# Projection stage of a DeltaNet mixer written out three buffers deep, with squares and score halves on ScalarE and inverse roots as a power on GpSimd

**Profile.** The page is one execution under the profiler, slowest core; times in us unless marked ns, Lnnn a source line. Parts: engine busy times, 40 slices in busy tenths (PEclk is TensorE's granted clock), DMA queues, the critical chain, the costliest instruction groups (busy, mean ns, idle before and its releaser), DMA issues. The chain is left out here.

```text
span 473.5 us, 20013 instructions
## 1 busy us (share of the span) xinstructions
PE 360.1 (76%) x8080; PEld 290.7 (61%) x8080; DVE 282.1 (60%) x627; ACT 190.1 (40%) x436; POOL 253.8 (54%) x309
## 2 busy tenths in 40 slices
PE   0568897775478799999972721499999999999980
PEld 0346566453356677777751621389899899887760
DVE  2636767588415447777766779446756765664440
ACT  3446657453224447777754520132233123211110
POOL 1342222799499953555553500628777777766221
PEclk9978879775556659999995555599999999999985
DMA  6013225335688246888640340213344334234111
GB/s 203 13 50 106 100 100 158 110 111 173 132 223 226 55 124 184 248 250 249 208 154 3 102 169 0 55 32 51 57 63 54 59 62 59 35 45 50 23 15 16
DMA packets 38929, 48.85 MB, mean 103 GB/s; under 512 B 12790, under 2 KB 34886, under 8 KB 38616
## 3 DMA queue, kind: packets, MB, share of 16 engines
q0 software_dynamic: 10288, 20.06, 19.4%
q1 hardware_dynamic: 27994, 26.26, 18.2%
q10 hardware_dynamic: 592, 1.77, 1.3%
HBM read 30.05 MB, written 16.45 MB: 98 GB/s over the span
## 5 line engine op out<-in xcount | busy, mean ns | idle before, releaser
L1649 POOL DMA_INDIRECT out<-yo,give x39 | 68.3, 1750 | 47.4 <-DVE yo L1626 37.6
L1515 PE MATMUL ps<-xs,w_up 128*128 128x256 f16 (+1 forms) x552 | 77.8, 260 | 2.2 <-issue 2.0
L1515 PEld LDWEIGHTS ps<-xs,w_up 128*128 x552 | 53.1, 98 | 12.6 <-issue 3.5
L1633 POOL DMA_INDIRECT row<-d_x,take x39 | 39.6, 1015 | 36.1 <-SPq L1488 24.5
L1568 ACT ACTIVATE xb<-xs 64x256 f16<-64x256 f16 (+1 forms) x23 | 8.8, 384 | 113.2 <-DVE xs L1590 113.2
L1626 DVE TENSOR_SCALAR yo<-ps,slot_gate 128x192 f32<-128x192 f32 x39 | 14.8, 414 | 49.7 <-PE ps L1535 49.7
L1618 DVE TENSOR_TENSOR hl<-hw,hh 128x512 f16<-128x512 f32 (+1 forms) x69 | 42.6, 617 | 2.4
L1535 PE MATMUL ps<-pjh,hh 128*128 x234 | 42.7, 250 | 0.4 <-DVE hl L1618 0.4
L1535 PE MATMUL ps<-pjh,hl 128*128 x234 | 42.4, 248 | 0.0
L1535 PE MATMUL ps<-pjl,hh 128*128 x234 | 42.3, 248 | 0.0
L803 POOL TENSOR_SCALAR kx<-kvt,cst 128x192 f32<-128x192 f32 x32 | 29.0, 920 | 18.0 <-PE ps L1104 17.9
(11 more groups left out here) (239 smaller groups left out, 905.9 us busy)
## 6 DMA issues: line engine op xcount, KB each, us to landing
pjs<-wproj POOLq DMA_DIRECT2D x7, 576.0 KB, 7.1
d_kv<-kvw SPq DMA_DIRECT2D x8, 384.0 KB, 2.5
d_pt<-w_up SPq DMA_DIRECT2D x16, 192.0 KB, 2.3
kvt<-d_kv SPq DMA_DIRECT2D x16, 192.0 KB, 3.4
pt<-d_pt SPq DMA_DIRECT2D x16, 192.0 KB, 3.1
x_sb<-wfc POOLq DMA_DIRECT2D x8, 384.0 KB, 5.2
fcs<-wfc POOLq DMA_DIRECT2D x6, 384.0 KB, 4.6
d_q<-qw SPq DMA_DIRECT2D x8, 192.0 KB, 2.7
```

Source lines behind the costliest of these rows:

```text
L1515: last = nc.tensor.matmul(ps[:, NP * u + m // 2, (m % 2) * n:(m % 2 + 1) * n], w[k][:, m * 128:(m + 1) * 128], x, start=(k == 0), stop=(k ...
L1633: nc.gpsimd.indirect_dma_start(row[s % RB][:, half, :], None, d_x.rearrange("p t c -> (p t) c"), bass.IndirectOffsetOnAxis(ap=take[:, at:a ...
L1649: nc.gpsimd.indirect_dma_start(out, bass.IndirectOffsetOnAxis(ap=give[:, at:at + 1], axis=0), yo[s % YB][:, half, :], None, compute_op=ALU ...
```

**Timings so far.**

| | us |
|---|---|
| median of 3 runs | 477.52 |
| lowest, highest run | 475.38, 480.64 |
| span of the profiled execution | 473.5 |

**Task.**

```python
def l2norm(x, eps=1e-06):
    return x * jax.lax.rsqrt(jnp.sum(x * x, axis=-1, keepdims=True) + eps)
...
q = l2norm(heads(jax.nn.silu(t @ Wq)))
k = l2norm(heads(jax.nn.silu(t @ Wk)))
v = heads(jax.nn.silu(t @ Wv))
beta = jax.nn.sigmoid(t @ Wb).transpose(0, 2, 1)
o = delta_rule_chunked(q, k, v, beta)
...
def step(S, inp):                      # one chunk of the delta rule
    kk = jnp.einsum('bhid,bhjd->bhij', ki, ki)
    T = eye + jnp.where(strict, bi[..., :, None] * kk, 0.0)
    rhs = bi[..., None] * (vi - jnp.einsum('bhcd,bhde->bhce', ki, S))
    U = jax.scipy.linalg.solve_triangular(T, rhs, lower=True)
    qk = jnp.einsum('bhid,bhjd->bhij', qi, ki)
    ...
...
x = x + conv(_ln_c(x), ...)            # _ln_c, _ln_t: layer norms, (v - m) / sqrt(var + eps)
t = t + ffn(_ln_t(t), ...)             # 8 experts, top 2
```

**Patch.** The loop over batches is written out on every engine. k, v and q have three buffers instead of two, tokens are turned three batches ahead and projected two batches ahead of the scores; the projection of a batch is split into its two tiles, which TensorE does between the two turns and the two scores of an earlier batch. The squares move from GpSimd to ScalarE. The root on ScalarE and the reciprocal on VectorE become one power of -0.5 on GpSimd, after an addition of eps on VectorE; the same is done for both layer norms. The dense copy of q moves from VectorE to GpSimd. The k half of the masked scores is read from PSUM by ScalarE in two scaled parts, which VectorE adds. The last stores of the stage are issued ahead of the load of the inverse. In the scan the elimination of the later half is spread 3, 3, 2, 2, 5 columns over the first five chunks instead of 3 each. Long removed blocks are left out below.

```diff
-INVERSE = {4: (0, 4), 5: (4, 8), 6: (8, 12), 7: (12, 15)}
+INVERSE = {4: (0, 4), 5: (4, 7), 6: (7, 10), 7: (10, 15)}
+LATER = {0: (0, 3), 1: (3, 6), 2: (6, 8), 3: (8, 10), 4: (10, 15)}
...
             chain(nc.vector.tensor_tensor(ta, me, mn, ALU.subtract))
             chain(nc.vector.tensor_tensor(ta, ta, ta, ALU.mult))
             chain(nc.vector.tensor_tensor(tb, st_sb[:, lo:hi, 2], st_sb[:, lo:hi, 5], ALU.add))
-            nc.vector.scalar_tensor_tensor(ta, tb, 1.0 / C, ta, ALU.mult, ALU.add).then_inc(eps_done, 1)
+            chain(nc.vector.scalar_tensor_tensor(ta, tb, 1.0 / C, ta, ALU.mult, ALU.add))
+            chain(nc.vector.tensor_scalar(ta, ta, eps, None, ALU.add))
...
             kqT = [sbm(f"kqT{u}", [128, 3, 2, TP]) for u in range(2)]
-            early_s = sbm("early_s", [1, 4])
-            gm = sbm("gm", [128, 3, 4, 2 * CH])
+            part = [w_up[3][:, j, :].bitcast(f32).rearrange("p (s a r i) -> p s a r i", s=2, a=3, r=4) for j in range(2)]
+            early_s = sbm("early_s", [1, 1])
...
+                    def store_kvq(b):
+                        sp.wait_ge(kn_done, b + 1)
+                        sp.dma_start(d_kv[2 * b:2 * b + 2, :, :].rearrange("t p c -> p t c"),
+                                     kvw[b % 3][:, :, :, :].rearrange("p t h d -> p t (h d)")).then_inc(st_kv[b % 3], 16)
+                        sp.wait_ge(q_in, b + 1)
+                        sp.dma_start(d_q[2 * b:2 * b + 2, :, :].rearrange("t p c -> p t c"),
+                                     qw[b % 3][:, :, :, :].rearrange("p t h d -> p t (h d)")).then_inc(st_q[b % 3], 16)
...
                             load_lanes(sp, lane_n, 0, ln_ld)
                         if b == 5:
                             for c in range(DEEP):
                                 load_kv(sp, c)
                                 load_q(sp, c)
                                 load_p(sp, c)
...
+                    sp.wait_ge(s_inv, 2 * (CH - 1))
+                    for c in range(DEEP):
+                        load_inverse(sp, c)
+                    sp.wait_ge(s_wo, 16)
+                    for u in range(3):
+                        sp.wait_ge(st_kv[u], 16 * len(range(u, B, 3)))
...
-                    def squares(b, u):
-                        pool.wait_ge(kv_out, ONE + 2 * b + 2)
-                        pool.wait_ge(qb_out, ONE + 2 * b + 2)
-                        pool.wait_ge(ss_done, ONE + b)
-                        nc.gpsimd.tensor_tensor(sqw[u][:, :, 0:H, :], kvw[u][:, :, :, 0:D],
-                                                kvw[u][:, :, :, 0:D], ALU.mult).then_inc(sq_done, 1)
-                        nc.gpsimd.tensor_tensor(sqw[u][:, :, H:2 * H, :], qw[u][:, :, :, :],
-                                                qw[u][:, :, :, :], ALU.mult).then_inc(sq_done, 1)
...
+                    def deviation(part):
+                        lo, hi = PARTS[part]
+                        pool.wait_ge(s_dv, STATISTICS * (part + 1))
+                        pool.wait_ge(s_eps, 1)
+                        nc.gpsimd.tensor_tensor(rstd[:, lo:hi], tmpa[:, lo:hi],
+                                                eps_c[:, 0:1].broadcast_to([128, hi - lo]), ALU.pow).then_inc(s_rs, 1)
+                    def lengths(b):
+                        u = b % 2
+                        pool.wait_ge(ss_done, b + 1)
+                        if b >= 2:
+                            pool.wait_ge(kn_done, b - 1)
+                        nc.gpsimd.tensor_tensor(rnw[u][:, :, :].rearrange("p t h -> p (t h)"),
+                                                ssw[u][:, :, :].rearrange("p t h -> p (t h)"),
+                                                eps_c[:, 0:1].broadcast_to([128, 4 * H]), ALU.pow).then_inc(rn_done, 1)
+                    def dense_q(b):
+                        pool.wait_ge(kn_done, b + 1)
+                        nc.gpsimd.tensor_copy(qw[b % 3][:, :, :, :], qn[b % 2][:, :, :, 0:D]).then_inc(q_in, 1)
 
...
+                    deviation(0)
+                    residual(0)
+                    residual(1)
+                    unit_lanes(0)
+                    deviation(1)
+                    lengths(0)
+                    residual(2)
+                    unit_lanes(1)
+                    dense_q(0)
+                    residual(3)
+                    for b in range(B):
+                        if b + 1 < B:
+                            lengths(b + 1)
+                        if b + 4 < B:
+                            residual(b + 4)
+                        if b + 1 < B:
+                            dense_q(b + 1)
+                        if b in INVERSE:
+                            inverse(b)
...
+                    def squares(b):
+                        act.wait_ge(kv_out, 2 * b + 2)
+                        act.wait_ge(qb_out, 2 * b + 2)
+                        if b >= 2:
+                            act.wait_ge(sm_done, b - 1)
+                        nc.scalar.activation(sqw[b % 2][:, :, 0:H, :], kvw[b % 3][:, :, :, 0:D], ACT.Square)
+                        nc.scalar.activation(sqw[b % 2][:, :, H:2 * H, :], qw[b % 3][:, :, :, :], ACT.Square)\
+                            .then_inc(sq_done, 1)
...
+                    def out_scores(b, j):
+                        act.wait_ge(p_ready, 2 * b + j + 1)
+                        if b:
+                            act.wait_ge(nb_in, 2 * b + j - 1)
+                        for a in range(2):
+                            last = nc.scalar.activation(part[j][:, a, :, :, :], scores[:, :, :, 0, a * CH:(a + 1) * CH],
+                                                        ACT.Copy, scale=cst[:, MP0 + a:MP0 + a + 1])
+                        last.then_inc(part_out, 1)
...
-                    def lengths(b, u):
-                        act.wait_ge(ss_done, ONE + b + 1)
-                        if not first_use(b):
-                            act.wait_ge(rn_done, ONE + b - 1)
-                        nc.scalar.activation(rnw[u][:, :, :], ssw[u][:, :, :], ACT.Sqrt, bias=eps_c[:, 0:1])\
-                            .then_inc(sn_done, 1)
...
-                            act.wait_ge(g_done[j], ONE + b)
-                            for k, (filled, taken) in enumerate(((kT_filled, kT_out), (qT_filled, qT_out))):
...
-                            nc.scalar.activation(early_s[:, 2:3], eps_c[0:1, 0:1], ACT.Silu)
-                    out_tT(0, 0)
-                    out_kvq(0, 0, 0)
...
+                    def sums(b):
+                        u = b % 2
+                        dve.wait_ge(sq_done, b + 1)
+                        nc.vector.tensor_reduce(ssw[u][:, :, :], sqw[u][:, :, :, :], AX.X, ALU.add).then_inc(sm_done, 1)
+                        nc.vector.tensor_scalar(beta[:, 2 * b:2 * b + 2, :], beta[:, 2 * b:2 * b + 2, :], 0.5, 0.5,
+                                                ALU.mult, ALU.add)
+                        dve.wait_ge(sm_done, b + 1)
+                        nc.vector.tensor_scalar(ssw[u][:, :, :], ssw[u][:, :, :], 1e-6, None, ALU.add).then_inc(ss_done, 1)
+                    def norm(b):
+                        u = b % 2
+                        dve.wait_ge(rn_done, b + 1)
+                        nc.vector.tensor_tensor(kvw[b % 3][:, :, :, 0:D], kvw[b % 3][:, :, :, 0:D],
                                                 rnw[u][:, :, 0:H].unsqueeze(3).broadcast_to([128, 2, H, D]), ALU.mult)
-                        nc.vector.tensor_tensor(qw[u][:, :, :, :], qw[u][:, :, :, :],
+                        if b >= 2:
+                            dve.wait_ge(qT_filled, 2 * b - 2)
+                            dve.wait_ge(q_in, b - 1)
+                        nc.vector.tensor_tensor(qn[u][:, :, :, 0:D], qw[b % 3][:, :, :, :],
                                                 rnw[u][:, :, H:2 * H].unsqueeze(3).broadcast_to([128, 2, H, D]), ALU.mult)\
...
+                    def masked_q(b, j):
+                        dve.wait_ge(g_done[j], b + 1)
+                        if b:
+                            dve.wait_ge(st_pt[j], 16 * b)
                         nc.vector.tensor_tensor(
                             ptw[j][:, :, :, :], scores[:, :, :, 1, :],
...
+                            cst[:, MU0:MU0 + 32].unsqueeze(1).unsqueeze(1).broadcast_to([128, 3, 4, 32]), ALU.mult)\
+                            .then_inc(p_ready, 1)
+                    def scaled_k(b, j):
+                        i = 2 * b + j
+                        dve.wait_ge(part_out, i + 1)
+                        if b:
+                            dve.wait_ge(st_n[j], 16 * b)
+                        nc.vector.tensor_tensor(nw[j][:, :, :, :], part[j][:, 0, :, :, :], part[j][:, 1, :, :, :], ALU.add)\
                             .then_inc(nb_in, 1)
-                        dve.wait_ge(nb_in, ONE + 2 * b + j + 1)
+                        dve.wait_ge(nb_in, i + 1)
+                        dve.wait_ge(ss_done, b + 1)
                         nc.vector.tensor_tensor(
```

(177 more changed lines are left out.)

301 lines of the change are left out of this document (81 added, 220 removed).

**Forecast.** Up to batch 3 a ring of short dependent steps, with VectorE waiting for GpSimd's squares, was taken to bound the projection stage, then GpSimd's elimination. Gains of 14 + 1 + 2 = 17 us off 477.5 gave 461 us, range 451 to 470.

**After the run.** The edit cost 6.8% of the run time.

The changed kernel takes 510.97 us (median of 4 runs, 508.72 to 513.47), the kernel before 478.8 us beside it; the ratio is 1.068 (95% interval 1.063 to 1.073). The forecast was 461 us.

A forecast was written before the change was run, and what follows sets the result against it.

The forecast's parts named there:

- perhaps 1 us is saved: GpSimd's elimination in the projection stage: two squares leave each batch, a copy and a power come in; 34 us hardly changes.
- near the sum of the operations on TensorE or ScalarE: Projection stage: basis for the estimated batch of 8.5 us, once the wait for squares and the table loads are gone.
- the strongest way to the other side: Unpriced GpSimd power takes some 8 us, batch 12 us or more, elimination longer, about 488 us; slower by over 1%: chance 0.04.
- A batch gets shorter by 2 us, to 8.5.: Projection stage: batch falls from 10.7 to 8.5 us, about 2 us less for each of four batches, 8 us.
- The elimination starts 14 us earlier and keeps its 34 us.: Projection stage: scores of batch 3 are stored at 62 instead of 76.42 us, so GpSimd's elimination starts about 14 us earlier.
- The start of the stage: Projection stage: batches 0 and 1 are projected without waiting for each other, an estimated gain of 6 us.
- The barrier behind it falls from 6.5 to about 4 us.: End of the projection stage: the last stores no longer follow the load of the inverse; counted as 2 us.
- The seam of scan and experts moves by under 1 us.: Between scan and experts: root and reciprocal become a power, worth under 1 us either way.
- The scan stays as it is.: Scan, after the projection stage: no change in its length was forecast.
- the 17 forecast: Total gain forecast, all in the projection stage: 14 + 1 + 2 = 17 us off 477.5.

**Why the prediction was wrong.**

**The main cause.** The inverse root as a power on GpSimd takes 8.03 us for 128x48 elements, 30 times the 0.27 us of a multiplication in the same instruction. With the multiplication in its place, and nothing else of the program changed, the kernel took 463.2 us instead of 511.0. With that power alone in place of root and reciprocal in the batches of the kernel before, that kernel took 526.9 us instead of 476.7. Both together leave no other cause of that size.

**The step that failed.** The forecast counted a copy and a power against the two squares that leave GpSimd and wrote "perhaps 1 us is saved"; it had no row for the power and priced it like any small operation, and its batch of 8.5 us, "near the sum of the operations on TensorE or ScalarE", has no term for the power between the sums and the scaling at all. The runs showed 8.03 us there, in each of the eight batches. It named the true outcome as the strongest way to the other side, with the true figure, some 8 us, and gave it a chance of 0.04. A term without a row that stands in every batch should have had a wide price in the sum or a large chance. That alternative was itself sized too small, at 488 us where the kernel took 511. It counts on a batch of 12 us or more and a longer elimination but gives no sum; its 10.5 us in all are less than the later start of the elimination (12.0 us) or its greater length (14.5 us) alone, and it has nothing for the seam of scan and experts (5.4 us) and the scan (7.5 us).

**A batch gets shorter by 2 us, to 8.5.** Right in direction without the power (7.5 to 7.9 us with the multiplication in its place), wrong with it: 12.8 us instead of 10.7. VectorE scales with the power's result, does its other operations in order (4.7 us) and sums for the next power: 8.05 + 4.7 us. With the power on half of the elements, in two operations, it took 4.6 us and the batch 9.7, and the kernel 489.5 us.

**The elimination starts 14 us earlier and keeps its 34 us.** It started 12.0 us later, and took 48.5 us, because two powers of 8 us lie inside it. With the multiplication it started 16.5 us earlier (68.1 us) and took 33.1. The start of the stage gained as forecast there: VectorE's sums of the first two batches were 5.6 us apart instead of 12.5.

**The barrier behind it falls from 6.5 to about 4 us.** Right: 4.5 us. The reason given, the earlier issue of the last stores, was not tried alone.

**The seam of scan and experts moves by under 1 us.** Wrong: 5.4 us longer. The power of 128x16 took 2.9 us, and the barrier opened 3.3 us after GpSimd's last operation, 0.6 us after VectorE's. With the root back there alone the kernel took 504.7 us.

**The scan stays as it is.** Wrong by 7.5 us in the profiled execution, and this isn't settled. In every kernel here with the loop written out the scan was 132 to 137 us long, against 128.8 before, also with the multiplication (132.8 us). The third chunk followed the second after 12.4 to 13.2 us instead of 9.5; with the power alone in the kernel before, whose loop is as it was, after 9.4. So this gap goes with the rest of the change and not with the power. The spread of the elimination over the chunks isn't it: put back, in a kernel with the inverse root computed by small operations on VectorE, it gave 473.0 for 470.2 us. Two things differ between the traces of the two kernels: TensorE's clock is 0.50 to 0.55 from 12 to 36 us after the start of the scan, where it was 0.63 to 0.65, and TensorE's waits for nothing that the profile shows are 13.2 us in the scan instead of 9.7. A low clock alone doesn't bring the gap: with the power alone in the kernel before the clock was 0.50 from 12 to 24 us after the start of the scan, and the third chunk still came after 9.4 us. The cause stays open.

**Without the power the structure came near the forecast, in part by luck.** With the multiplication in place of the power, which leaves the inverse roots out, the kernel took 463.2 us, near the 461 of the forecast, and 13.6 us less than the kernel before (476.8 us). In the traces the projection stage was 19.4 us shorter, more than the 17 forecast, while the scan was 4.1 and the seam 2.6 us longer, which the forecast had at nothing. With the inverse roots of the batches computed on VectorE, by a shift of bits and two of Newton's steps (operations of about 0.2 us each), and the root of the seam put back, the kernel took 467.6 us against 477.3 for the kernel before (ratio 0.979): the structure pays once the power is out of it.

The page GPSIMD Engine Reference of the Trainium skill, section Performance versus the Vector engine, puts two-input elementwise work on GpSimd at about half VectorE's speed. For the multiplication the traces are no worse than that (0.27 us on GpSimd; a product of the same size took 0.21 on VectorE). The section says nothing of a power, and with 8.03 us for one the figure doesn't carry over.

**What to carry to other kernels.**

An operation that no row prices is the first thing to measure, before anything is built on it: one measured power on 48 elements a partition would have settled this change. Moving work to an idle engine pays only if the chain that it stands in doesn't get longer. Here 2 to 3 us of small operations on VectorE, which had no gap left (467.6 and 470.2 us), beat 5.2 us of them on a GpSimd with little else to do (478.6 us). Root and reciprocal with two table loads of 1.28 us on ScalarE took 478.4 us, with the power at the seam still in the kernel; both beat 8 us of power (511.0 us). And ask which engine arrives last at a barrier; here GpSimd as the last one cost 2.7 us beside its operation.

**What the runs showed of the hardware.**

- The power on GpSimd took 1.05 us for 128x4, 2.28 for 128x12, 2.94 for 128x16 and 8.03 for 128x48: about 0.16 us for each further element of a partition, on top of some 0.4 us.
- TensorE's granted clock in the projection stage was mostly lower where a batch was longer: 1.00 with the multiplication (7.5 to 7.9 us), 0.82 before (10.7 us), 0.74 in the changed kernel (12.8 us). The length of a batch doesn't fix it: with half of the power (9.7 us) it was 0.71 from 30 to 62 us. These are means of two levels. In the changed kernel TensorE stood still for 2.6 us ahead of 58.0 us, waiting for VectorE; from 59 to 61 us the clock was 0.50 and from 62 to 66 us 1.00. The products of 96x384 followed each other every 0.16 us at 1.00 (52.6 to 53.6 us) and every 0.32 us at 0.50 (46.5 to 48.5 us). In the changed kernel TensorE still waited 21.1 us for VectorE from 30 to 90 us, so the lower level isn't what set the length of a batch there.
- The barrier between scan and experts opened 3.3 us after the last operation ahead of it where that was GpSimd's (a power or a multiplication), and 0.6 us after it where it was VectorE's.
- The table loads of ScalarE took 1.28 us each, and the next operation followed at once (a load from 80.99 to 82.27 us, the next operation at 82.29). The page ScalarE: Activation LUTs of the Trainium skill, section What ACT_TABLE_LOAD costs, has the same 1283 ns and puts a drain of 1380 ns on top; in the trace of the kernel before none shows, and the load starts at 80.99 us, 0.02 us after the operation ahead of it.
